# Wide attention with values of two heads side by side in column tiles, paired keys and shifts turned through DRAM

**Profile.** The page is one execution under the profiler, slowest core; times in us unless marked ns, Lnnn a source line. Parts: engine busy times, 40 slices in busy tenths (PEclk is TensorE's granted clock), DMA queues, the critical chain, the costliest instruction groups (busy, mean ns, idle before and its releaser), DMA issues. The chain is left out here.

```text
span 2031.5 us, 28863 instructions
## 1 busy us (share of the span) xinstructions
PE 1832.3 (90%) x10314; PEld 788.6 (39%) x10314; DVE 1317.7 (65%) x1761; ACT 1015.8 (50%) x1449; POOL 751.7 (37%) x890
## 2 busy tenths in 40 slices
PE   6999999999778999999686879999968997799998
PEld 3444444444332222222554444444432222444443
DVE  5667666764468899896369535655548883455554
ACT  3566666666346777788224222333316776233332
POOL 1566666667122111111005005555511110255554
PEclk8999999999888999999778779999979998699999
DMA  5000000001033321111000001100023211010111
GB/s 223 1 22 22 22 12 22 22 12 32 12 119 117 122 61 55 60 56 38 6 1 0 0 17 32 33 34 31 21 73 104 72 48 29 23 36 31 31 36 32
DMA packets 72709, 87.47 MB, mean 43 GB/s; under 512 B 23600, under 2 KB 46392, under 8 KB 72336
## 3 DMA queue, kind: packets, MB, share of 16 engines
q1 hardware_dynamic: 72592, 85.93, 13.5%
HBM read 64.40 MB, written 20.98 MB: 42 GB/s over the span
## 5 line engine op out<-in xcount | busy, mean ns | idle before, releaser
L1103 DVE TENSOR_REDUCE mx_n<-ps 128x2 f32<-128x1024 f32 x384 | 452.7, 1212 | 62.6 <-PE ps L999 60.2
L1612 POOL TENSOR_TENSOR arena<-arena 128x512 bf16<-128x512 f32 x256 | 289.5, 1132 | 262.9 <-DVE arena L1567 262.9
L1527 ACT ACTIVATE arena<-ps 128x512 f32<-128x512 f32 x256 | 152.9, 597 | 377.7 <-PE ps L1487 377.7
L691 POOL TENSOR_TENSOR pbuf<-pbuf 128x512 bf16<-128x512 f32 x256 | 274.5, 1078 | 167.5 <-ACT pbuf L529 165.2
L1567 DVE TENSOR_TENSOR arena<-arena,ps 128x512 f32<-128x512 f32 x256 | 175.3, 685 | 203.6 <-PE ps L1487 167.5
L1090 ACT ACTIVATE pbuf<-ps 128x1024 f32<-128x1024 f32 x258 | 262.8, 1025 | 81.9 <-PE ps L1011 71.9
L1487 PE MATMUL ps<-arena,moe 128*128 128x512 bf16 (+1 forms) x768 | 291.9, 380 | 0.0
L561 DVE TENSOR_REDUCE mx<-ps 128x1 f32<-128x512 f32 x256 | 175.7, 688 | 131.9 <-PE ps L395 128.5
L1485 PE MATMUL ps<-arena,moe 128*128 128x512 bf16 x512 | 199.3, 389 | 19.6 <-DVE arena L1555 15.2
L529 ACT ACTIVATE pbuf<-ps 128x512 f32<-128x512 f32 x256 | 152.6, 597 | 128.2 <-PE ps L447 124.9
L1486 PE MATMUL ps<-arena,moe 128*128 128x512 bf16 x512 | 199.0, 389 | 0.0
(11 more groups left out here) (243 smaller groups left out, 2788.3 us busy)
## 6 DMA issues: line engine op xcount, KB each, us to landing
arena<-e_w SPq DMA_DIRECT2D x64, 256.0 KB, 3.0
arena<-n_q SPq DMA_DIRECT2D x96, 96.0 KB
arena<-n_k SPq DMA_DIRECT2D x96, 96.0 KB
std<-a_rec SPq DMA_DIRECT2D x32, 256.0 KB, 3.9
moe<-moe_w SPq DMA_DIRECT2D x1, 6144.0 KB, 24.5
std<-n_rec SPq DMA_DIRECT2D x24, 256.0 KB
n_q<-arena SPq DMA_DIRECT2D x8, 384.0 KB, 3.0
n_k<-arena SPq DMA_DIRECT2D x8, 384.0 KB, 3.2
```

The source lines that it names most:

```text
L691: nc.gpsimd.tensor_tensor(p_low[:, u % 4, :], pbuf[:, u % 4, :], parts(pbuf[:, u % 4, :])[:, :, 1], ALU.subtract).then_inc(sem("a_rest"), 1)
L1103: nc.vector.reduce_max(mx_n[:, g % 2, at:at + 2], self.slot("d", n), AX.X).then_inc(self.s("max"), 1)
L1612: nc.gpsimd.tensor_tensor(hid_rest[n % 4], hid[n % 4], parts(hid[n % 4])[:, :, 1], ALU.subtract) \
```

**Old kernel.**

- median of 3 runs: 2025.93 us (2019.8 to 2041.74)
- profiled execution, its span: 2033.31 us, 2031.5 us
- TensorE busy in the span: 1832.3 us (90%)
- VectorE, ScalarE, GpSimd busy: 1317.7, 1015.8, 751.7 us
- row maximum (L561): 256 of 688 ns
- exponential (L529): 256 of 597 ns
- matmuls of L394, L408 (pass 1, values): 256 each, 388 and 391 ns from start to modelled end
- ScalarE's eviction of sums, of values (L502, L504): 580 and 591 ns

**Reference program.**

```python
n, s, _ = X.shape                        # 4, 512, 128; X is the layer-normed x
Q = (X @ Wq).reshape(n, s, 4, 4, 64)     # group, head of the group, width
K = (X @ Wk).reshape(n, s, 4, 64)
V = (X @ Wv).reshape(n, s, 4, 64)
raw = jnp.einsum('bsgwe,btge->bstgw', Q, K * 64 ** -0.5)
attn = jax.nn.softmax(raw, axis=2)
A = jnp.einsum('bstgw,btge->bsgwe', attn, V).reshape(n, s, 1024)
x = x + X + A @ Wpost
```

**Patch.** The values of two heads now go into one bank: each 128x128 weight becomes pieces of 32 columns in four tile columns, and four such matmuls stand side by side; the sums come from further pieces, of ones, in a bank of their own. The values are done once in four units (two blocks of two heads), with six slots of exponentials. Keys are projected for two groups by one matmul. The negated maxima are turned by VectorE's block transpose and a trip through DRAM, in place of four matmuls and four evictions. Copies of queries move from VectorE to ScalarE, pass 1 runs 24 units ahead, and the evictions of a group are two of sums and two of values.

```diff
 UNITS = HH * TPC
-LEAD_A = 3
+LEAD_A = 8
+P_SLOTS = 6
...
-        o_bank = [ps[:, 4 + i, :] for i in range(2)]
+        o_bank, sum_bank = ps[:, 4, :], ps[:, 5, :]
...
-        AT_K, AT_Q, AT_V, AT_TURN, AT_PROJECT = 0, (2, 6), 10, 14, 15
-        NORM_AT, RECIP_U = (11, 14), 7
+        AT_K, AT_Q, AT_V, AT_PROJECT = 0, (2, 6), 12, 15
+        NORM_AT, RECIP_U, NEGATE_U = (11, 13), 6, UNITS - 1 - LEAD_A
+        def unit(u):
+            p, i, j = u // PAIRS, u % PAIRS // 2, u % 2
+            return p, i, 2 * p + j
...
                 bank, done = take("k", g, 0)
-                nc.tensor.matmul(bank, wide_k[:, (g % HH) * P:(g % HH + 1) * P], ch(xn, g // HH), start=True, stop=True).then_inc(done, 1)
+                at = (g % HH) * DA
+                nc.tensor.matmul(bank, wide_k[:, at:at + P], ch(xn, g // HH), start=True, stop=True).then_inc(done, 1)
...
-            def values(n):
-                g, u = n // UNITS, n % UNITS
-                m, h, i = g % 3, u // TPC, u % TPC
-                if u == 0:
+            def values(k):
+                g, p, first = k // 4, k % 4 // 2, k % 2 * 2
+                if k % 4 == 0:
                     pe.wait_ge(sem("a_vset"), g + 1)
-                pe.wait_ge(sem("a_rest"), n + 1)
-                if i == 0 and n // TPC >= 2:
-                    pe.wait_ge(sem("a_oset"), n // TPC - 1)
-                o = DA if h % 2 == 0 else 0
-                v_parts, p_cut = parts(va[m][:, i, o:o + P]), parts(pbuf[:, u % 4, :])[:, :, 1]
-                nc.tensor.matmul(o_bank[h % 2], v_parts[:, :, 1], p_cut, start=(i == 0), stop=False)
-                nc.tensor.matmul(o_bank[h % 2], v_parts[:, :, 0], p_cut, start=False, stop=False)
-                nc.tensor.matmul(o_bank[h % 2], v_parts[:, :, 1], p_low[:, u % 4, :], start=False,
-                                 stop=(i == TPC - 1)).then_inc(sem("a_av"), 1)
+                pe.wait_ge(sem("a_rest"), 4 * k + 4)
+                if first == 0 and k >= 2:
+                    pe.wait_ge(sem("a_oset"), k // 2)
+                    pe.wait_ge(sem("a_sums"), k // 2)
+                for i in (first, first + 1):
+                    at = 4 * k + 2 * (i - first)
+                    high = [parts(p_all[(at + j) % P_SLOTS])[:, :, 1] for j in range(2)]
+                    low = [p_low[(at + j) % P_SLOTS] for j in range(2)]
+                    for part, weights in ((0, high), (1, high), (0, low)):
+                        for j in range(2):
+                            for half in range(2):
+                                r = slice(DA * j + 32 * half, DA * j + 32 * half + 32)
+                                nc.tensor.matmul(o_bank[r], va[g % 3][:, part, i, 32 * half:32 * half + 32], weights[j],
+                                                 start=(i == 0 and part == 0 and weights is high),
+                                                 stop=(i == TPC - 1 and weights is low))
+                    for part, weights in enumerate((high, low)):
+                        for j in range(2):
+                            r = slice(DA * j + 32 * part, DA * j + 32 * part + 32)
+                            last = nc.tensor.matmul(sum_bank[r], ones_a, weights[j], start=(i == 0), stop=(i == TPC - 1))
+                last.then_inc(sem("a_av"), 1)
...
             for g in range(NGA):
                 m = g % 3
                 for u in range(UNITS):
-                    h, i = u // TPC, u % TPC
+                    p, i, h = unit(u)
                     n = UNITS * g + u
                     ahead = n + UNITS + LEAD_A
                     if ahead < UNITS * NGA:
                         pass1(ahead // UNITS, ahead % UNITS)
-                    if i == 0:
-                        pe.wait_ge(sem("a_shset"), HH * g + h + 1)
+                    if u == 0:
+                        pe.wait_ge(sem("a_shput"), 16 * (g + 1))
                     if n >= 2:
                         pe.wait_ge(sem("a_exp"), n - 1)
                     q = slice(i * P, (i + 1) * P)
-                    nc.tensor.matmul(tscore[u % 2], ka[m][:, q], st_a[m][:, h, :], start=True, stop=False)
-                    nc.tensor.matmul(tscore[u % 2], kc[m][0:DA + NSH, h, q], st_b[m][0:DA + NSH, h, :],
+                    nc.tensor.matmul(tscore[u % 2], ka[g % 4][:, q], st_a[m][:, h, :], start=True, stop=False)
+                    nc.tensor.matmul(tscore[u % 2], kc[g % 4][0:DA + 2, 1, q], st_b[m][0:DA + 2, h, :],
                                      start=False, stop=True).then_inc(sem("a_t"), 1)
-                    if n >= 2:
-                        values(n - 2)
+                    if n >= 5 and n % 4 == 1:
+                        values((n - 5) // 4)
                     if g + 2 < NGA:
-                        if u == AT_K:
+                        if u == AT_K and g % 2 == 0:
                             project_k(g + 2)
                         if u in AT_Q:
                             project_q(g + 2, AT_Q.index(u))
                     if u == AT_V and v_half(g):
                         project_v(*v_half(g))
-                    if u == AT_TURN and g + 1 < NGA:
-                        turn_shift(g + 1)
                     if u == AT_PROJECT and g >= 1:
                         project_out(g - 1)
-            values(UNITS * NGA - 2)
-            values(UNITS * NGA - 1)
+            values(4 * NGA - 1)
...
             def high_k(g):
-                bank = job("k", g, 0)
-                nc.scalar.activation(ka[g % 3], bank, ACT.Copy).then_inc(sem("a_khi"), 1)
-            def high_q(g, h):
-                bank = job("q", g, h // 2)
-                r = slice(DA * (h % 2), DA * (h % 2) + DA)
-                nc.scalar.activation(st_a[g % 3][r, h, :], bank[r], ACT.Copy).then_inc(sem("a_qhi"), 1)
+                bank = job("k", g - g % 2, 0)
+                r = slice(DA * (g % 2), DA * (g % 2) + DA)
+                nc.scalar.activation(ka[g % 4][r], bank[r], ACT.Copy).then_inc(sem("a_khi"), 1)
+            def high_q(g, h, other):
+                r, to = slice(DA * (h % 2), DA * (h % 2) + DA), slice(DA - DA * (h % 2), 2 * DA - DA * (h % 2))
+                if other:
+                    act.wait_ge(sem("a_qhi"), HH * g + h + 1)
+                    nc.scalar.activation(st_a[g % 3][to, h, :], st_a[g % 3][r, h, :], ACT.Copy) \
+                        .then_inc(sem("a_qcopy"), 1)
+                else:
+                    bank = job("q", g, h // 2)
+                    nc.scalar.activation(st_a[g % 3][r, h, :], bank[r], ACT.Copy).then_inc(sem("a_qhi"), 1)
...
-            def copy_out(g, h):
-                act.wait_ge(sem("a_av"), UNITS * g + TPC * h + TPC)
+            def copy_sums(g, p):
+                act.wait_ge(sem("a_av"), 4 * g + 2 * p + 2)
                 if g >= 2:
-                    act.wait_ge(sem("a_norm"), 2 * (g - 2) + h // 2 + 1)
-                if g >= 1:
-                    act.wait_ge(sem("a_gath"), 16 * g)
-                r, other = DA * (h % 2), DA - DA * (h % 2)
-                nc.scalar.activation(sums_a[:, h, :], o_bank[h % 2][other:other + 32, :], ACT.Copy) \
-                    .then_inc(sem("a_sums"), 1)
-                nc.scalar.activation(o_pair[g % 2][r:r + DA, h // 2, :], o_bank[h % 2][r:r + DA, :], ACT.Copy) \
-                    .then_inc(sem("a_oset"), 1)
+                    act.wait_ge(sem("a_gath"), 32 * (g - 1))
+                nc.scalar.activation(sums_a[g % 2][:, p, :], sum_bank, ACT.Copy).then_inc(sem("a_sums"), 1)
+            def copy_out(g, p):
+                if g >= 2:
+                    act.wait_ge(sem("a_norm"), 2 * (g - 2) + p + 1)
+                nc.scalar.activation(o_pair[g % 2][:, p, :], o_bank, ACT.Copy).then_inc(sem("a_oset"), 1)
...
                 for u in range(UNITS):
                     n = UNITS * g + u
                     if g + 2 < NGA:
-                        if u == AT_K + 1:
-                            high_k(g + 2)
-                        if u - 1 in AT_Q or u - 2 in AT_Q:
-                            high_q(g + 2, (3, 4, 7, 8).index(u))
-                    if u == AT_V + 1 and v_half(g):
+                        if u in (1, 2) and g % 2 == 0:
+                            high_k(g + 1 + u)
+                        if u in (4, 5, 8, 9):
+                            high_q(g + 2, (4, 5, 8, 9).index(u), False)
+                        if u in (6, 7, 10, 13):
+                            high_q(g + 2, (6, 7, 10, 13).index(u), True)
+                    if u == AT_V + 2 and v_half(g):
                         set_v(*v_half(g))
                     act.wait_ge(sem("a_t"), n + 1)
-                    if n >= 4:
-                        act.wait_ge(sem("a_av"), n - 3)
-                    nc.scalar.activation(pbuf[:, u % 4, :], tscore[u % 2], ACT.Exp, scale=DA ** -0.5) \
+                    if n >= P_SLOTS:
+                        act.wait_ge(sem("a_av"), (n - P_SLOTS) // 4 + 1)
+                    nc.scalar.activation(p_all[n % P_SLOTS], tscore[u % 2], ACT.Exp, scale=DA ** -0.5) \
```

(211 more changed lines are left out.)

18 lines of the change are left out of this document (3 added, 15 removed).

**Outcome.** Run time went down by 1.4%.

The changed kernel takes 2002.25 us (median of 4 runs, 1991.99 to 2003.49) against 2025.64 us of the kernel before in the same comparison: a ratio of 0.9862, 95% interval 0.983 to 0.9894. Its profiled execution took 2003.49 us with a span of 2001.7 us.

A forecast was written before the change was run, and what follows sets the result against it. TensorE was taken to bound the wide stage: values 44 us, key projections 7 and turns some 4 make 55 us, less 24 us of new waits, 31 us saved; 1994 us predicted, range 1964 to 2026.

The forecast's parts named there:

- That the stage is TensorE's: Wide stage: TensorE, busy 49.92 of 50 us at full clock, bounds it; ScalarE, VectorE and GpSimd are busy 33.00 to 34.50.
- the size of the values' gain: Wide values in four units: 1.95 us for 2.64, 0.7 us gained, 44 us over 64 blocks.
- a spacing of 71 ns: Slower case: narrow value matmuls keep it, values gain only 24 us, waits reach 3.5 us a group; near 2045 us.
- Half the key projections: Wide stage on TensorE: half of them saved, 8 x 0.86 = 7 us.
- the matmuls that turned the row maxima: Wide stage on TensorE: the turns are worth some 4 us.
- The longer way of the shifts through DRAM: Wide stage: two DMAs with eight units of lead, should stay hidden.
- New waits: Wide stage: part of the gain becomes waits for other engines, 1.5 us a group, 24 us.
- VectorE's row maxima beside its other work: Against pass 1 and transposed scores, 0.88 us a unit: 0.69 us of row maximum plus query and normalisation work.
- the last low part: A block's values wait for GpSimd's last low part, 1.08 us; counted within the 1.5 us a group.
- the wait for both evictions of the single banks: The single value and sum banks wait for both evictions; counted within the 1.5 us a group.

**Why the prediction was right, and where its terms were off.**

The main cause of the gain is that the values' matmuls (exponentials by V) of two heads share TensorE's columns. TensorE bounded the wide stage before (49.92 of 50 us) and bounds it after (48.55 of 50), and in four units eight rounds of four narrow matmuls, with their edges, take 2.01 us where twelve wide matmuls took 2.68 (means of ten groups). Over a group of 16 units that is 2.67 us less, in a group that fell by 2.32, from 29.56 to 27.24 us. Leaving out two more of the eight rounds, the product with the low part of the values, shortened the group by another 1.69 us, and the kernel to 1970.07 us, so TensorE's work is still what a change is paid in.

- **That the stage is TensorE's, and the size of the values' gain: right.** Forecast were 1.95 us a block and 44 us in all; measured 2.01 us, and 16 x 2.67 = 43 us. The danger named, a spacing of 71 ns as four fp32 matmuls in the narrow attention have it, did not come: eight narrow bf16 matmuls start in 0.46 us, 57 ns each. What the block has above 8 x 0.22 lies at its edges, 0.09 us going in and about 0.11 coming out, where the tile's shape changes. With pieces of 64 columns beside sums of 32 the shape changes three times more in a block, and the group took 1.4 us longer. By the Trainium skill, "TensorEngine Tiling (Array Packing)", Key Properties, a change of the tiling mode drains the engine; the late starts agree, about 0.1 us at each change.
- **Half the key projections, and the matmuls that turned the row maxima: right.** Forecast 7 and 4 us; by the traces the projections fell by 0.43 us and the turns by 0.22 us a group, 16 times 6.9 and 3.5 us. No run put either back alone. The longer way of the shifts through DRAM stayed hidden, as forecast: no transposed scores start late for it.
- **New waits: right in kind, too large in size.** The prediction named VectorE's row maxima beside its other work, the last low part and both evictions. Forecast 1.5 us a group, 24 us; measured 0.98 us, 16 x 0.98 = 16 us. Half of it, 0.50 us, is one wait of pass 1 for a row maximum behind VectorE's addition and reciprocal of the sums, 0.13 us another wait of pass 1. The addition took 0.73 us while GpSimd worked and 0.17 us where it did not, so by estimate these 0.56 us alone make up the 0.50 us; no run shows that. The rest is at the values: they start 0.18 us late twice, once for the last low part and once, at the group's third block of four units, for the evictions.
- **What kept the waits small was only half seen.** The prediction named the wait for both evictions of the single banks as a cost. It did not say that two heads in one bank is also what halves the evictions: two of 0.6 us for a pair of heads and not four. With the evictions cut in two and everything else kept, the kernel took 2026.17 us, as much as before the change, and the wide stage 518.8 us, for 492.1 in the changed kernel and 521.8 before: nearly all of the gain hangs on it, with the evictions where this change has them in ScalarE's program. The banks had been complete for 2.38 us when the first of the evictions that delay the values began, so an earlier place might hide four as well; no run tried it. With wide values and four evictions in the new order the kernel took 2073.87 us, for 2028.42 of the kernel before beside it. There TensorE starts 2.68 us a group late, 2.06 of it at values: blocks of four units with one set of banks lose with the evictions at this place, unless the rounds saved pay for it.
- **The ends of the stage: left out of the sum.** Fifteen group periods fell by 35.3 us, but the first exponential comes 2.0 us later, with more of pass 1 ahead of it, the last group takes 2.1 us longer (18.9 to 21.0 us to its last exponential) and the end behind it 1.5 us. So 29.7 us are left of the stage. That this is near the 31 us forecast is luck in part, because waits 8 us too large and ends of 5.6 us left out nearly cancel. The ratio of 0.9862 is 28 us of 2025.64; the medians differ by 23.4 us.

**What to carry to other kernels.**

Where a weight fills only part of the columns, or half of it is ones, two heads side by side save rounds on a TensorE that bounds the stage; count rounds and not matmuls, add about 0.1 us for every change of tile shape, and keep one width within a block. When work is batched into blocks with a single set of banks, price the hand-over of the bank first, and look at where each eviction stands in its engine's program: with four short evictions the same block order lost 45 us against the old kernel with wide values, and broke even with narrow ones. An eviction of 128 partitions (592 and 606 ns) costs about as much as one of 32 or 64 (580 and 591 ns), so lay out results such that one evicts all.

**What was not expected of the hardware.**

- A change between tile widths costs 0.09 to 0.12 us, also between 64 and 32 columns (starts 0.31 and 0.34 us apart for 0.22).
- VectorE's addition on 128x16 (L613) took 0.73 us in thirteen of the sixteen groups and 0.55 us in one, with GpSimd's subtraction beside it, and 0.17 and 0.18 us in the two near the end of the stage in which GpSimd had nothing running. Here is the subtraction beside the addition of 290.07 to 290.80, and then an addition without one:

```profile
289.73 1.04 POOL L699 TENSOR_TENSOR arena<-pbuf 128x512 bf16<-128x512 f32 x1 [1.13 <-ACT pbuf L535]
```

```profile
450.96 0.17 DVE L613 TENSOR_TENSOR rsum<-rsum_parts 128x16 f32<-128x16 f32 x1
...
451.16 0.25 DVE L614 RECIPROCAL rsum<-rsum 128x16 f32<-128x16 f32 x1
...
451.46 2.04 POOL L699 TENSOR_TENSOR arena<-pbuf 128x512 bf16<-128x512 f32 x2 [1.30 <-ACT pbuf L535]
```

  In all fourteen the addition ends 0.03 or 0.04 us behind the subtraction (here 290.77). The reciprocal took 0.25 us with and without GpSimd beside it. By the Trainium skill, "GPSIMD Engine Reference", Specifications, GpSimd shares its SBUF interfaces with VectorE, and instructions of VectorE contend with it that have two SBUF inputs or run in a 2-port mode; the addition has two inputs and the reciprocal one, and the times agree. A negation with one input (L574) also went from 0.18 to 0.68 us beside GpSimd, so the number of inputs is not the whole of it; in what mode it ran, no row shows.
- Stages whose code is the same moved by up to 10 us between the two profiled executions: the first narrow attention took 413.7 us before and 423.7 after, the last narrow attention 250.4 and 244.0, the last mixture of experts 295.9 and 292.1. Over the first of them the granted clock had a mean of 0.95 before and 0.94 after. In the kernel after, the mean lay below the full clock in these two windows among others (its levels are 2.4 and 1.2 GHz):

```profile
670.00:680.00 10.00, 8.26 (x72) 1.93 (x72) 6.97 (x9) 5.72 (x7) 2.10 (x5) 0.83 0.33 103
740.00:750.00 10.00, 7.36 (x63) 2.13 (x62) 6.24 (x7) 4.97 (x6) 2.10 (x5) 0.88 0.24 71
```

Both stretches have TensorE busy for less than in their neighbours (9.6 of 10 us from 680 to 690). By estimate from the two means the lower clock is worth some 5 of the 10 us (0.06 x 423.7 less 0.05 x 413.7); whether it took that time or only accompanies it stays open. Over all unchanged stages the differences cancel.
